# GpSimd's step of the three-scale attention, with its six scatters placed one by one

## What was changed

GpSimd's step body is written out. Before, each of p = 0, 1, 2 ended with both scatters of one tile, back to back. After, every scatter (tile, rank) is called alone, with at least one other operation before and behind it. `scatter` takes the ranks as an argument. No operation is added or dropped, and the order of the others among themselves is kept, but for `split_low`, which stands before the first tile's second scatter and no longer before both.

```diff
--- before.py
+++ after.py
@@ -1143,14 +1143,14 @@
-    def scatter(self, pool, c, tiles=None):
+    def scatter(self, pool, c, tiles, ranks=(0, 1)):
         nt, j = self.chunks[c][1], c % self.NR
         pool.wait_ge(self.pos_done, c + 1)
         pool.wait_ge(self.normed, self.last_quad[c] + 1)
         pool.wait_ge(self.col_done, c + 1)
         pool.wait_ge(self.named, 2 * c + 2)
-        for i in range(nt) if tiles is None else tiles:
-            for k in range(2):
+        for i in tiles:
+            for k in ranks:
                 pool.indirect_dma_start(out=self.rows_dram, out_offset=bass.IndirectOffsetOnAxis(ap=self.pos[j][:, i, k:k + 1], axis=0),
                                         in_=self.row[j][:, i, :], in_offset=None).then_inc(self.scattered[j], 16)
@@ -1614,20 +1614,27 @@
                 pool.tensor_tensor(v, v, of_pair(fac[at.r % 2], p)[:, :, :, None].to_broadcast([R, HEADS, CLASSES, PLACES]),
                                    ALU.mult).then_inc(prob_done, 1)
+            def scatter(c, i, k):
+                if c is not None and i < d.chunks[c][1]:
+                    d.scatter(pool, c, (i,), (k,))
+
             def body(s):
-                for p in range(PAIRS):
-                    probs(*pair(s, p, -8))
-                    if p == 1:
-                        parts(s.ahead(-1))
-                    if p == 2:
-                        lower(s)
-                    if p == 2:
-                        shares(s.ahead(-1))
-                    if p == 0 and due(s.g - 1) and s.g % 3 == 1 and s.g // 3 <= EXPERTS:
-                        d.split_low(pool, s.g // 3 - 1)
-                    c = chunk(s, -5)
-                    if c is not None and p < d.chunks[c][1]:
-                        d.scatter(pool, c, (p,))
+                c = chunk(s, -5)
+                probs(*pair(s, 0, -8))
+                scatter(c, 0, 0)
+                if due(s.g - 1) and s.g % 3 == 1 and s.g // 3 <= EXPERTS:
+                    d.split_low(pool, s.g // 3 - 1)
+                probs(*pair(s, 1, -8))
+                scatter(c, 0, 1)
+                parts(s.ahead(-1))
+                scatter(c, 1, 0)
+                probs(*pair(s, 2, -8))
+                scatter(c, 1, 1)
+                lower(s)
+                scatter(c, 2, 0)
+                shares(s.ahead(-1))
+                scatter(c, 2, 1)
+                probs(*pair(s, 3, -8))
             steps(body)
```

## The program it belongs to

```python
for sc in SCALES:                      # (1, 2, 4)
    kh = k[:, ::sc].reshape(b, -1, H, HD).transpose(0, 2, 1, 3)
    vh = v[:, ::sc].reshape(b, -1, H, HD).transpose(0, 2, 1, 3)
    scores = jnp.einsum('bhqd,bhkd->bhqk', qh, kh) * scale
    w = jax.nn.softmax(scores, axis=-1)
    outs.append(jnp.einsum('bhqk,bhkd->bhqd', w, vh))
out = jnp.mean(jnp.stack(outs, axis=-2), axis=-2)
...
routing = jax.nn.softmax(xf @ Wr.T + br, axis=-1)
sel_w, sel_idx = jax.lax.top_k(routing, TOP_K)      # TOP_K = 2
```

## Where the time went without the edit

| | us |
|---|---|
| time, median of 3 runs (2139.96 to 2142.81) | 2140.55 |
| time of the profiled execution | 2134.75 |
| span of the profiled execution | 2133.0 |
| first and last start of `probs` (L1614) | 1176.6, 1633.9 |
| last start of a scatter (L1154) | 1661.8 |
| GpSimd busy in the span | 1427.1 (67%) |

### One profiled run, no edit

The page is one execution under the profiler, slowest core; times in us unless marked ns, Lnnn a source line. Parts: engine busy times, 40 slices in busy tenths (PEclk is TensorE's granted clock), DMA queues, the critical chain, the costliest instruction groups (busy, mean ns, idle before and its releaser), DMA issues. The chain is left out here.

```text
span 2133.0 us, 52256 instructions
## 1 busy us (share of the span) xinstructions
PE 1710.3 (80%) x16077; PEld 1186.6 (56%) x16077; DVE 1545.7 (72%) x4552; ACT 1423.4 (67%) x3231; POOL 1427.1 (67%) x1538
## 2 busy tenths in 40 slices
PE   6999999799999467777735878777874599999974
PEld 3555555588877345555522445444543477777753
DVE  4888888678887556656634888888875488888854
ACT  4777777588888445545504998899874377777750
POOL 3656556468888737767771588888877377767765
PEclk9999999799999689989956999999986799999985
DMA  6100000211111256656561111211101577777738
GB/s 117 25 0 0 0 0 1 85 62 46 45 45 48 90 150 182 177 160 181 163 245 31 36 61 58 89 60 50 55 29 39 192 233 231 232 228 227 232 116 360
DMA packets 162929, 233.72 MB, mean 110 GB/s; under 512 B 60033, under 2 KB 122742, under 8 KB 155279
## 3 DMA queue, kind: packets, MB, share of 16 engines
q1 hardware_dynamic: 134382, 170.16, 26.6%
q0 software_dynamic: 26880, 52.27, 7.3%
q10 hardware_dynamic: 1440, 8.59, 1.0%
HBM read 155.37 MB, written 79.23 MB: 110 GB/s over the span
## 5 line engine op out<-in xcount | busy, mean ns | idle before, releaser
L2603 POOL DMA_INDIRECT expert_out<-moe_yr,moe_to x448 | 495.4, 1106 | 256.7 <-DVE moe_yr L2582 134.9
L1154 POOL DMA_INDIRECT expert_rows<-d_row,d_pos x392 | 384.0, 980 | 105.2 <-issue 93.0
L2518 ACT ACTIVATE moe_ah<-moe_hps,moe_w 128x512 f32<-128x512 f32 (+1 forms) x336 | 230.4, 686 | 203.0 <-PE moe_hps L2468 200.3
L2559 DVE TENSOR_TENSOR moe_hl<-moe_ah,moe_hh 128x512 fp32r<-128x512 f32 (+1 forms) x336 | 235.8, 702 | 101.2 <-ACT moe_hh L2523 95.4
L1375 PE MATMUL scales_ptps<-ident,scales_pr 113*128 113x113 f32 x512 | 97.9, 291 | 104.0 <-DVE scales_sc L1483 53.3
L550 POOL TENSOR_TENSOR window_pr<-window_pr,window_rc 113x392 f32<-113x392 f32 x128 | 109.0, 852 | 106.6 <-DVE window_rc L494 106.6
L2466 PE MATMUL moe_hps<-moe_xh,moe_w 128*128 128x512 f32 (+1 forms) x336 | 138.7, 413 | 34.1 <-DMA moe_w<-moe_split 27.0
L1375 PEld LDWEIGHTS scales_ptps<-ident,scales_pr 113*128 113x128 f32 x512 | 59.8, 147 | 153.0 <-POOL scales_pr L1614 63.4
L2478 PE MATMUL moe_yps<-moe_hh,moe_w 128*128 128x512 f32 (+1 forms) x336 | 143.8, 428 | 0.9 <-DVE moe_hl L2559 0.9
L538 POOL TENSOR_TENSOR window_sc<-window_sc,window_mx 113x392 f32<-113x392 f32 x128 | 107.8, 842 | 50.3 <-DVE window_mx L468 49.4
L2454 PE MATMUL moe_xps<-ident,moe_xb 128*128 128x128 f32 x448 | 72.9, 287 | 83.8 <-DMA moe_xb<-expert_rows 83.7
(11 more groups left out here) (283 smaller groups left out, 5038.2 us busy)
## 6 DMA issues: line engine op xcount, KB each, us to landing
moe_w<-moe_split SPq DMA_DIRECT2D x56, 1026.5 KB
moe_xb<-expert_rows SPq DMA_DIRECT2D x112, 264.0 KB, 3.1
moe_w<-moe_split SPq DMA_DIRECT2D x56, 449.5 KB
c_yy<-expert_out SPq DMA_DIRECT2D x28, 448.0 KB, 7.1
final_yy<-expert_out SPq DMA_DIRECT2D x28, 448.0 KB, 8.0
expert_out<-moe_yr,moe_to POOLq DMA_INDIRECT x448
X<-in_x SPq DMA_DIRECT2D x32, 196.0 KB, 2.9
expert_rows<-d_row,d_pos POOLq DMA_INDIRECT x392
```

The lines of the kernel that those rows point to most:

```text
L1154: pool.indirect_dma_start(out=self.rows_dram, out_offset=bass.IndirectOffsetOnAxis(ap=self.pos[j][:, i, k:k + 1], axis=0), in_=self.row[j] ...
L2518: act.activation(ah[n % NH][0:P, :], hps[n % 3][0:P, :], func, bias=bias(b, k)[0:P]).then_inc(h_done, 1)
L2559: dve.tensor_tensor(hl[n % NH][0:P, :], ah[n % NH][0:P, :], hh[n % NH][0:P, :].bitcast(F32), ALU.subtract).then_inc(hl_done, 1)
L2603: pool.indirect_dma_start(out=y_dram, out_offset=bass.IndirectOffsetOnAxis(ap=to[j][:, t:t + 1], axis=0), in_=yr[j][:, t, :], in_offset=No ...
```

## Expected

It took a loop through four nearly balanced engines, with GpSimd's wait before `shares` in it, to set the step. Some 20 steps times up to 1.15 us is 23 us, less a fifth 18: 2122 us, range 2107 to 2139.

## Timing with the edit

The kernel now needs 0.88% more time.

The changed kernel takes 2161.07 us (median of 4 runs, 2155.14 to 2164.17), against 2141.68 us for the kernel before in the same comparison: ratio 1.0088, 95% interval 1.0069 to 1.0107. It is slower by 19.4 us; the forecast was 2122 us. The profiled execution took 2160.02 us, with a span of 2158.2 us. Of the 25.2 us between the two spans most arises in the phase of the change: the first `probs` starts 3.0 us later (1179.6 us against 1176.6), the last scatter 24.4 us later (1686.2 against 1661.8).

What follows compares the result with a forecast made beforehand.

Steps and rivals of the forecast that it cites:

- The step that failed: GpSimd's steps with scatters: some 20 of about 27 gain up to 1.15 us each, 23 us, less a fifth: 18 us.
- GpSimd's bare step hardly moves: GpSimd's step without waits: no work removed, three pairs of operations without a gap parted; estimate 0.1 us less.
- The wait ahead of `shares` would be filled, and the step shorter by it: On GpSimd, a scatter moved ahead of `shares` fills its 1.15 us wait for ScalarE; the loop shortens by 1.3 us.
- the loop: Last `probs`, TensorE's transposes, VectorE's operations, ScalarE's logarithms, `shares`, scatters, last `probs`; to shorten by one scatter, 1.3 us.
- The other side: VectorE, held in order, `factors` closer to next `probs`, loses 0.4 us in 27 steps: 2151 us; slower 0.10.

## Afterwards

### Why the prediction was wrong

**The main cause.** The forecast was 2122 us; the kernel took 2161.07. Moving tile 1's second scatter behind the third `probs` left the first one with `probs` right behind it, at the moment when VectorE comes to the subtraction of the two top logits (`d_gap`). That instruction reads two inputs from SBUF, and in this position it lasted 1.3 us instead of 0.16, ending with `probs`, in 18 of 33 steps: 32.2 us in all against 7.0. With this scatter alone moved in the old kernel it took 2162.1 us; with it alone moved back in the changed kernel, 2135.39; with the subtraction replaced by a one-input reduction (which adds the logits, and so leaves out the right gate weights) and the new order kept, 2127.96. The old kernel with that reduction took 2138.70, against 2139.93 without it.

**The step that failed.** That the change works through the place of the scatters was right, but the sum looked only at what the place does for GpSimd: some 20 steps that each win up to the 1.15 us wait ahead of `shares`, 18 us in all. It took VectorE's row of operations as of fixed length, and did not ask what each of them shares with the GpSimd operation that would run beside it. The term that was missing is some 1.2 us of VectorE in 18 of its 33 steps and less in 10 more; all in all 25.2 us, of which 8.8 us came back in `d_pick`, the comparison that marks the chosen experts. It is VectorE's other operation with two inputs in SBUF, and it now ran free of `probs`. The remaining 16.4 us stand beside a loss of 19.4.

**GpSimd's bare step hardly moves: right.** It was put at 0.1 us less; without its waits the plain step that was timed went from 12.94 to 12.61 us. A scatter behind another had a gap of 0.30 us and took 0.96, one that stood alone had 0.17 and took 1.01; the scatters' busy time in the phase went from 192.1 to 195.5 us.

**The wait ahead of `shares` would be filled, and the step shorter by it: the first half right, the second not.** From 1180 to 1620 us the wait fell from 37.0 to 26.4 us in the changed kernel, and to 14.3 where the stall was taken away. But I read it as the piece by which the loop would shorten. With tile 1's scatters back to back in the changed kernel it fell to 11.5 us, the scatters' own wait for the rows that ScalarE finishes rose from 3.3 to 32.0, and 2135.39 us against 2139.93 is no gain that can be told. Without the stall that new wait was 18.7 us, and the order was worth 10.7 us and not 18 (2127.96 against 2138.70, both with the one-input reduction), much of it perhaps from `d_pick`, which was 9.8 us shorter. So GpSimd's wait was largely slack: made earlier, it waits elsewhere. That VectorE's time counts in the step is shown by what the stall cost; that ScalarE, busy 372 of 420 us, holds the step too is likely but not shown.

**The other side.** As the strongest way to a loss I named VectorE, held in order, and 2151 us, but through `factors` standing closer to the next `probs` because `shares` comes later. The wait of `factors` for `shares` rose only from 1.2 to 4.1 us in all (1180 to 1620 us). The engine was right and the operation wrong.

**Could it be seen before?** Yes. The old profile has the same stall in another instruction: `d_pick`, from 189 to 1569 ns for nearly the same size. The line of the source in the old trace, over both phases that use it (ns: min/median/max):

```profile
engine op xcount: duration ns min/median/max, first and last start us, forms
L1072 DVE TENSOR_TENSOR d_pick<-iota,d_idx x66: 189/264/1569, 445.1 to 1652.6; 128x48 f32<-128x48 f32 x64, 128x32 f32<-128x32 f32 x2
```

And the timeline of the old kernel at one of them:

```profile
1427.39 0.96 POOL L1154 DMA_INDIRECT expert_rows<-d_row,d_pos  x1 [0.30 <-issue]
...
1428.09 1.27 DVE L1072 TENSOR_TENSOR d_pick<-iota,d_idx 128x48 f32<-128x48 f32 x1
...
1428.37 0.91 POOL L1614 TENSOR_TENSOR scales_pr<-scales_pr,scales_fac 113x416 f32<-113x416 f32 x1
```

A scatter, `probs` right behind it, and a VectorE operation of two SBUF inputs that starts beneath the scatter and ends at 1429.36, with `probs` at 1429.28. The Trainium skill (SBUF — State Buffer, section "Who interferes with whom") states that a VectorE instruction with two SBUF inputs contends with a GpSimd instruction that reads SBUF. The traces agree: 1.34 us for the subtraction beside `probs`, 0.16 for the one-input reduction at the same place.

### What to carry to other kernels

Before an operation of GpSimd is moved, list the VectorE operations with two SBUF inputs, and see beside what each of them will run; an instruction whose longest time is many times its shortest for one shape, as `d_pick` here, can be the mark of it. A wait on an engine is worth its length only if the engines that it waits for can come earlier too. The stall went away here by a change on the other engine, one input in place of two; a one-input form that gives the difference of the logits was not run.

### What the runs showed of the hardware that was not expected

A scatter of about 1.0 us does not hold up VectorE's two-input operation by itself. In the kernel before, where a second scatter follows, the subtraction `d_gap` starts 0.4 to 0.9 us into the first one in step after step, and took 0.16 or 0.17 us. With `probs` behind, it was held from beneath the scatter, some 0.4 us before `probs` shows as running, until `probs` ended. So the wait begins earlier than the trace draws the operation that causes it, but not at the start of the scatter: in the changed kernel with tile 1's pair put back, one `d_gap` started 0.17 us into a scatter, 0.82 us before `probs`, and took 0.16 us. Nor does it hold for every follower: `d_pick`, 0.55 us into a scatter with `lower` behind it (two short subtractions of GpSimd), took 0.26 us in the changed kernel. What sets `lower` apart was not tried.
